# One decoder layer on eight cores: PSUM results for norms, query rests and maxima, a strided clip, and new orders on every engine

### Which function is being tuned?

```python
# self-attention (x: 16 x 112 x 256)
scores = jnp.where(causal, (x @ Wq) @ (x @ Wk).T / 16, -jnp.inf)
v = x @ Wv
h = layer_norm(softmax(scores) @ v + v) * gamma + beta
x = layernorm(x + h @ Wfc + bfc)
# cross-attention (context: 16 x 375 x 192), 16 heads
attn = jnp.clip(jnp.einsum('bhqd,bhkd->bhqk', q, k) * scale, -10000.0, 10000.0)
attn = jax.nn.softmax(attn, axis=-1)
attn = jnp.where(jnp.any(jnp.isnan(attn)), 1.0 / Nkv, attn)
x = layernorm(x + jnp.einsum('bhqk,bhkd->bqhd', attn, v) @ Wo + bo)
# feed-forward; fp4_linear rounds x and w in blocks of 16, then multiplies
h = silu(fp4_linear(x, w_gate)) * fp4_linear(x, w_up)
x = layernorm(x + fp4_linear(h, w_down))
```

### What does the change do?

The residual sums of all norms are written back into the PSUM bank of the product, and the norm reads that bank and writes SBUF. The rests of the queries and the negated maxima are kept in PSUM too (the maxima in column 376 of their score banks, the one behind the floor column). The clip writes a tile of its own, with 125 columns out of every 128. The NaN replacement is folded into scale and bias of the copy that adds the value bias. Sequence 0 has its own steps up to its queries, with banks of its own, and the lists of all engines are in a new order: among others, the absolute values of the weights are taken in halves and at other pairs, and the sum, root and norm of sequence 0 stand between pairs. The diff is cut to its core.

```diff
         qslots = sb("qslots", [N, NB, H, SLOTS, HD], BF16)
-        qrest = hs
...
-        nmx, shift = sb("nmx", [N, HEADS]), sb("shift", [N, HEADS])
-        soft = sb("soft", [N, PROBS, 2, NKF])
+        shift = sb("shift", [N, HEADS])
+        soft, clipped = sb("soft", [N, PROBS, 2, NKF]), sb("clipped", [N, 2, 2, KC, 128])
         prob = [sb(f"prob{i}", [KP, KC, G * N]) for i in range(ROOMY)]
-        nanmask = sb("nanmask", [128, 1], I32)
+        nanmask, keep, abias = sb("nanmask", [128, 1], I32), sb("keep", [128, 1]), sb("abias", [128, DK, NB])
...
         gate_bank, up_bank = ((0, 2), (4, 6)), ((1, 3), (5, 1))
 
-        q_at = (bank[0][0:N, 0:D], bank[2][0:N, 0:D])
-        mean_at = bank[2][:, 508:512]
+        q_at = (bank[0][0:N, 0:D], bank[6][0:N, 0:D])
+        x1T_bank = (bank[1], bank[7])
+        mean_at = bank[0][:, 508:512]
+        value_banks = ((4, 5), (7, 6))
+        hT_bank = (bank[0], bank[1])
+        pT_at = (bank[3][0:N, T:T + N], bank[2][0:N, 0:N])
...
+
+        def clipped_of(g):
+            return clipped[:, g // 2 % 2, g % 2, :, 0:KP]
 
...
                 sp.dma_start(to[:], of).then_inc(keys_in, 16)
             sp.dma_start(rows[:].rearrange("p r d -> p (r d)"), rows_in.partition_broadcast(N)).then_inc(x_in, 16)
             sp.dma_start(x_nat[:], x_own).then_inc(x_in, 16)
+            sp.dma_start(wfc[:], Wfc).then_inc(late_in, 16)
             sp.dma_start(raw[0][:], w_gate).then_inc(ffn_in[0], 16)
             sp.dma_start(bq_row[:], bq_in).then_inc(bq_read, 16)
-            sp.dma_start(wfc[:], Wfc).then_inc(late_in, 16)
             sp.dma_start(xwq[:], xWq).then_inc(cross_in, 16)
             sp.dma_start(raw[1][:], w_up).then_inc(ffn_in[1], 16)
+            stack_keys(0, 0, 1)
             sp.dma_start(xwo[:], xWo).then_inc(out_in, 16)
             load_scan(0)
-            stack_keys(0)
-            load_scan(1, 2, 3)
+            stack_keys(0, 2)
+            load_scan(1)
             sp.dma_start(raw[2][:], w_down).then_inc(ffn_in[2], 16)
-            load_scan(4)
-            stack_keys(1)
-            load_scan(5, 6, 7, 8, 9, 10)
+            load_scan(2)
+            stack_keys(1, 0, 1)
+            load_scan(3)
+            stack_keys(1, 2)
+            load_scan(4, 5, 6, 7, 8, 9, 10)
...
-            keys(1, 0)
-            means()
-            keys(1, 1)
-
...
 
+            keep_warm(2, bank[7])
+            turn_hs(0)
+            keys(1, 0)
+            project_hs(0)
+            turn_hs(1)
+            means()
+            keys(1, 1)
+            project_hs(1)
+            turn_x1(0)
             queries(0)
-            queries(1)
-            scan_keys()
-            values(1)
-            scan_queries()
+            values(0, 0)
+            turn_x1(1)
+            values(0, 1)
             turn_queries(0, 0)
             turn_queries(0, 1)
+            values(0, 2)
...
+                    if done == 0:
+                        pe.wait_ge(nan_read, 1)
+                    elif done == 2:
+                        pe.wait_ge(x2_ok, 1)
                     else:
-                        pe.wait_ge(exp_ok, (HEADS - 2, HEADS)[n // 2])
+                        pe.wait_ge(w_kept, done)
...
             scores(10)
             turn_soft(16, 17)
             heads_of(3)
-            turn_gate_up(0, 0)
+            scan_values(9, 10)
 
             scores(11)
             turn_soft(18, 19)
-            turn_gate_up(0, 1)
+            turn_gate_up(0, 0, 1)
 
             scores(12)
             turn_soft(20, 21)
@@ -642,40 +660,39 @@
 
             scores(13)
             turn_soft(22, 23)
-            pe.wait_ge(att_ok, 1)
-            turn_gate_up(0, 2)
+            turn_att(0)
 
             scores(14)
             turn_soft(24, 25)
-            turn_att(0)
+            project_att(0)
             heads_of(5)
 
             scores(15)
             turn_soft(26, 27)
-            project_att(0)
 
             turn_soft(28, 29)
+            turn_gate_up(0, 2)
             heads_of(6)
-            turn_gate_up(1, 0, 1)
+            turn_gate_up(1, 0)
 
             turn_soft(30, 31)
-            turn_gate_up(1, 2)
+            turn_gate_up(1, 1, 2)
+            heads_of(7)
             turn_x2(0)
-            heads_of(7)
             gate(0, 0)
+            turn_heads(1)
             up(0, 0)
-            turn_heads(1)
+            turn_att(1)
             gate(0, 1)
+            project_att(1)
             up(0, 1)
             turn_down(0, 1, 2)
-            turn_att(1)
-            project_att(1)
-            keep_warm(2, bank[6])
             turn_hidden(0, 0)
-            turn_hidden(0, 1)
             turn_x2(1)
+            keep_warm(2, bank[4])
             gate(1, 0)
             up(1, 0)
+            turn_hidden(0, 1)
             gate(1, 1)
             up(1, 1)
...
-            def magnitude(w):
-
-                act.wait_ge(w_grid, CUTS * (w + 1))
-                nc.scalar.activation(magnitudes[w][:, :], wt0[w % 2][:], ACT.Abs, scale=STEP).then_inc(w_abs, 1)
+            def magnitude(w, *halves):
+
+                for half in halves:
+                    part = slice(half * WCOLS // 2, (half + 1) * WCOLS // 2)
+                    act.wait_ge(w_grid, CUTS * w + CUTS // 2 * (half + 1))
+                    nc.scalar.activation(magnitudes[w][:, part], wt0[w % 2][:, part], ACT.Abs, scale=STEP).then_inc(w_abs, 1)
...
                     if p >= PROBS:
-                        act.wait_ge(soft_ps, 2 * (p - PROBS + 1))
+                        act.wait_ge(clip_ok, 2 * (p - PROBS + 1))
...
             def att_turned(b):
                 act.wait_ge(aT_ps, b + 1)
+                act.wait_ge(nan_ok, 1)
                 for k in range(DK):
-                    last = nc.scalar.activation(attT[b][:, k, :], bank[a_bank[b]][:, k * N:(k + 1) * N], ACT.Identity, bias=bvT[:, k:k + 1])
+                    last = nc.scalar.activation(attT[b][:, k, :], bank[a_bank[b]][:, k * N:(k + 1) * N], ACT.Identity, scale=keep[:, 0:1], bias=abias[:, k, b:b + 1])
                 last.then_inc(aT_cp, 1)
...
             weights(0)
+            magnitude(0, 0)
             weights(1)
-            queries_kept(1, 1)
             weights_turned(0)
+            queries_high(1)
+            magnitude(0, 1)
             weights(2)
             weights_turned(1)
-            magnitude(1)
+            queries_kept(1, 0)
             weights(3)
             weights_turned(2)
+            queries_kept(1, 1)
+            values_out(1, 1)
             weights(4)
             weights_turned(3)
+            values_out(1, 0)
             weights(5)
             weights_turned(4)
             weights(6)
             weights_turned(5)
             weights(7)
             weights_turned(6)
+            magnitude(1, 0)
             weights(8)
             weights_turned(7)
+            magnitude(1, 1)
             weights(9)
             weights_turned(8)
             weights(10)
             heads_sum(0)
-            gate_up_kept(0, 0)
             weights_turned(9)
             weights(11)
-            gate_up_kept(0, 1)
+            gate_up_kept(0, 0, 1)
             weights_turned(10)
-            magnitude(2)
             weights(12)
             weights_turned(11)
+            magnitude(2, 0)
             weights(13)
-            gate_up_kept(0, 2)
+            att_turned(0)
             weights_turned(12)
+            magnitude(2, 1)
             weights(14)
-            att_turned(0)
             weights_turned(13)
             weights(15)
             nc.scalar.activation(silu_table[:, :], clampc[:, :], ACT.Silu)
             weights_turned(14)
+            gate_up_kept(0, 2)
             x_magnitude(0)
+            gate_up_kept(1, 0)
             weights_turned(15)
-            gate_up_kept(1, 0, 1, 2)
+            gate_up_kept(1, 1, 2)
+            x2_turned(0)
             heads_sum(1)
-            x2_turned(0)
             silu(0, 0)
...
             down_kept(0)
             down_kept(1)
             down_kept(2)
-            att_turned(1)
-            hidden_magnitude(0, 0)
+            x_magnitude(1)
+            hidden_turned(0, 0)
...
+            def moments(src, st, mv, b, var_ok):
+
+                dve.wait_ge(ln_step, steps.next())
+                nc.vector.bn_stats(st[:, b, :], src).then_inc(ln_step, 1)
+                dve.wait_ge(ln_step, steps.next())
+                nc.vector.bn_aggr(mv[:, b, :], st[:, b, :]).then_inc(var_ok, 1)
+
+            def normed(to, src, mv, rstd, b, root_ok, done):
+
+                dve.wait_ge(root_ok, b + 1)
+                nc.vector.tensor_scalar(to[:, b, :], src, mv[:, b, 0:1], rstd[:, b:b + 1], ALU.subtract, ALU.mult).then_inc(done, 1)
 
...
+
+            def hs_moments(b):
+                at = bank[b][0:N, 0:D]
                 dve.wait_ge(pv_ps, b + 1)
-                nc.vector.scalar_tensor_tensor(out=hs[:, b, :], in0=bank[b][0:N, 0:D], scalar=row[:, 2, b:b + 1], in1=vs[:, b, :],
```

(147 more changed lines are left out.)

179 lines of the change are left out of this document (78 added, 101 removed).

### Where does the old version spend its time?

The page is one execution under the profiler, slowest core; times in us unless marked ns, Lnnn a source line. Parts: engine busy times, 40 slices in busy tenths (PEclk is TensorE's granted clock), DMA queues, the critical chain, the costliest instruction groups (busy, mean ns, idle before and its releaser), DMA issues.

```text
span 150.6 us, 1877 instructions; the slowest of 8 cores (147.0 to 150.6 us)
## 1 busy us (share of the span) xinstructions
PE 107.0 (71%) x632; PEld 72.8 (48%) x638; DVE 95.9 (64%) x181; ACT 60.3 (40%) x135; POOL 74.7 (50%) x106
## 2 busy tenths in 40 slices
PE   6599893999767452974997885791797330899960
PEld 2198562767655222843676653580554310457440
DVE  1003799696989953899586898994025379018861
ACT  3010533146388008853368975536213521212210
POOL 7994063661449999999920199581000042100222
PEclk9968999699999955598579999568579995559997
DMA  5899969999999809100000000000000000000001
GB/s 85 233 248 295 396 188 116 123 287 410 171 124 190 274 15 350 55 0 0 0 4 0 0 0 0 4 0 0 0 0 0 0 4 0 0 0 2 0 29 32
DMA packets 5499, 13.69 MB, mean 91 GB/s; under 512 B 753, under 2 KB 2642, under 8 KB 5490
## 3 DMA queue, kind: packets, MB, share of 16 engines
q1 hardware_dynamic: 5490, 13.58, 37.0%
HBM read 11.04 MB, written 0.23 MB: 75 GB/s over the span
## 4 chain that ended last, share of the span: by engine, by line
PE 37%; DVE 30%; POOL 12%; ACT 9%; issue 5%; DMA 4%; POOLq 0%; SPq 0%; ACTq 0%; DVEq 0%
PE ps L287 31%; PE ps L290 6%; DVE soft L1027 5%; DVE nmx L1016 4%; DMA wqk<-in_Wqk 4%; DVE shift L1022 3%; POOL wt L1247 3%; POOL wt L1250 3%; DVE vs L940 3%; POOL wt L1225 2%; DVE hs L940 2%; ACT soft L777 2%; POOL wt L1244 1%; DVE raw L906 1%; ACT wdT L695 1%
## 5 line engine op out<-in xcount | busy, mean ns | idle before, releaser
L1027 DVE TENSOR_SCALAR soft<-soft 112x375 f32<-112x375 f32 x32 | 20.9, 658 | 3.9 <-ACT soft L777 3.9
L290 PE MATMUL ps<-ident,soft 112*125 112x112 f32 x96 | 18.1, 321 | 7.4 <-DVE soft L1027 6.7
L290 PEld LDWEIGHTS ps<-ident,soft 112*125 112x125 f32 x96 | 16.0, 229 | 10.9 <-issue 8.3
L777 ACT ACTIVATE soft<-ps,shift 112x376 f32<-112x376 f32 x32 | 16.7, 580 | 9.0 <-DVE shift L1022 8.7
L1016 DVE TENSOR_REDUCE nmx<-ps 112x2 f32<-112x750 f32 x16 | 14.9, 930 | 4.6 <-PE ps L287 4.4
L1225 POOL TENSOR_TENSOR wt<-raw,fsc 112x352 f32<-112x352 f32 x3 | 2.5, 825 | 29.8 <-DVE raw L906 29.8
L695 ACT COPY prob<-ps 125x336 f32<-125x336 f32 x32 | 13.2, 456 | 4.6 <-PE ps L290 4.5
L287 PE MATMUL ps<-kst,qst 97*112 97x376 bf16 x32 | 8.9, 367 | 6.6 <-ACT soft L777 4.3
L1078 DVE TENSOR_TENSOR raw<-raw,ps 112x352 f32<-112x352 f32 x4 | 2.1, 522 | 15.3 <-PE ps L287 15.2
L1225 POOL TENSOR_TENSOR wt<-raw,wsc 128x352 f32<-128x352 f32 x12 | 9.4, 805 | 3.4 <-DVE wsc L922 3.4
L1225 POOL TENSOR_TENSOR raw<-wt,wsc 128x352 f32<-128x352 f32 x12 | 9.3, 800 | 0.0
(11 more groups left out here) (161 smaller groups left out, 248.9 us busy)
## 6 DMA issues: line engine op xcount, KB each, us to landing
scan<-in_scan SPq DMA_DIRECT2D x8, 500.5 KB, 8.8
kst<-kparts SPq DMA_DIRECT2D x12, 188.0 KB, 8.4
kparts<-in_scan SPq DMA_DIRECT2D x2, 500.5 KB, 5.1
raw<-in_w_gate SPq DMA_DIRECT2D x1, 704.0 KB, 11.6
raw<-in_w_up SPq DMA_DIRECT2D x1, 704.0 KB, 12.4
raw<-in_w_down SPq DMA_DIRECT2D x1, 704.0 KB, 13.6
cT<-in_ctxT SPq DMA_DIRECT2D x1, 562.5 KB, 9.7
wqk<-in_Wqk SPq DMA_DIRECT2D x1, 512.0 KB, 6.0
```

The lines of the kernel that those rows point to most:

```text
L290: return nc.tensor.transpose(o, i, idt)
L777: nc.scalar.activation(soft_of(g), score_bank(g)[0:N, 0:NKF], ACT.Exp, bias=shift[:, g:g + 1]).then_inc(exp_ok, 1)
L1027: nc.vector.tensor_scalar(soft_of(g)[:, 0:NK], soft_of(g)[:, 0:NK], 1.0, soft_of(g)[:, NK:NKF], ALU.min, ALU.max).then_inc(clip_ok, 1)
```

### What were the times without the change?

| what | before |
|---|---|
| time, median of 2 runs | 153.61 us (153.57 to 153.65) |
| profiled execution, its own time | 152.36 us |
| profiled execution, span of the slowest core | 150.6 us |
| TensorE matmul busy | 107.0 us (71%) |
| VectorE busy | 95.9 us (64%) |
| ScalarE busy | 60.3 us (40%) |
| GpSimd busy | 74.7 us (50%) |
| granted TensorE clock, mean, slowest core | 0.835 |

### What happened to the run time?

New time over old: 1.034, so slower.

The change made the kernel slower. It took 159.04 us (median of 11 runs, 156.65 to 160.18) beside 153.39 us for the kernel before (median of 10), with a ratio of 1.034 and a 95% interval of 1.027 to 1.041. In some executions of each kernel part of the cores run longer, mostly at a lower granted clock; medians of times hold them, ratios leave them out, and the profile after comes from one of them (160.09 us; the median of its cores' spans is 154.4 us, against 152.4 to 153.7 in undisturbed ones).

A forecast was written before the change was run, and what follows sets the result against it. Bounds: the in-order ring of VectorE, ScalarE and TensorE over 16 pairs, and serial chains on both sides. 6 + 2.6 + 4 + 3 + 5 + 3 - 5 - 2 (the last for TensorE's lower clock) = 16.6 us off 153.6: 137 us, range 130 to 147.

The forecast's parts named there:

- The 6 us for ScalarE's idle time: In the ring: ScalarE's 7.58 us idle ahead of the second weight's absolute value holds back ready exponentials; moving it later frees about 6 us.
- The head's 3 us: At the head: running sequence 0 ahead of sequence 1 should give 3 us more.
- the 5 us for the end of sequence 0: Stretch from sequence 0's norm at 98.17 to its heads' copy at 106.79, now mostly inside the ring: 5 us gained.
- GpSimd's late root: Between pairs 13 and 14: sequence 0's root waits behind the third weight's rounding, so its norm can stop the ring: 5 us lost.
- every gain turns into a wait: Strongest opposite case: GpSimd's root and key transfers queued behind the weights hold the ring; time stays at 154 us.
- The contention: VectorE's SBUF operations stretch while GpSimd works; PSUM operands and strided clips save 2.6 us at the head, 4 on the path.
- sequence 1's tail: Behind the ring: sequence 1 waits 17 us from the copy to its norm at 124.05; turns placed earlier take 3 us off.
- The key transfers: Ring: key transfers queued behind the weights might, with GpSimd's root, hold it until gains become waits; time stays at 154 us.

### Why was the prediction wrong?

The prediction was 137 us with 130 to 147; measured were 159.0 us, a ratio of 1.034. The sum had six gains and two losses. By stages, it put a gain of 5.6 us on the head, ahead of the ring of 16 pairs of heads, 8 on the tail behind it, and 3 net on the ring. Head and tail gained 6.4 and 10.6 us, and the ring lost 22.8. Two steps failed. The 6 us for ScalarE's idle time came to about 1. And the work that was moved from head and tail into the ring was priced at nothing there. What made the kernel slower than before is one stop in that ring, which had been forecast as a loss.

**The main cause.** ScalarE's absolute value of the second weight was moved from the turned pair 1 to pairs 6 and 7. GpSimd, which rounds the weight from it, then sat idle for 17.4 us and did the rounding late. It waited 6.0 us more for the absolute values of the third weight, and no run tells the two weights apart. It takes the root of sequence 0's variance behind the third weight's rounding. VectorE waited 6.2 us for that root, and since its norm now stands between pairs 13 and 14, ScalarE and TensorE stopped for about 7 us. With the absolute values put back earlier, the median core's last VectorE instruction came at 146.0 us in place of 152.1, and with 146.3 in the kernel before. With them put back and the norm behind the ring as well, the ratio to the kernel before was 1.001 (0.995 to 1.007), so lifting this stop is enough to undo the loss of 3.4%. It explains the loss and not the missing gain: with the absolute values put back the ring still took 17 us more than before, as much as head and tail had won.

**The failed step: "Its later place frees about 6 us."** The prediction read 7.58 us of ScalarE's idle time ahead of the absolute value as loss for the ring. But VectorE set the pace there: it was busy for 30.5 of the first half's 34.6 us, and its list shows the stop as one wait of 2.5 us on six cores and 3.9 on two. With only that move made in the kernel before, VectorE was idle for the same 4 us of the first half, which fell by 5.4 us and the second grew by 5.6. Both follow the contention, which moved with GpSimd's later work: clips and shifts shrank by 4.9 us in the first half and stretched in the second, on core 0 the clips from 533 to 769 ns in the mean and the shifts from 456 to 772. The ratio was 0.993 (0.988 to 0.999): 6 us were forecast and about 1 came. There GpSimd's 8.5 us of slack ahead of the third weight took up the delay. In the changed kernel, where the norm stands in the ring and the third weight's absolute value is later too, taking both absolute values earlier brought 6.1 us.

**The other failed step: what moves into the ring costs nothing there.** The head's 3 us and the 5 us for the end of sequence 0 were counted as gains, with no term for the same work between the pairs. Of the ring's 22.8 us, the stop takes about 6.5 and VectorE's early steps for the end of sequence 0 take 4.0, both in the second half. The first half grew by 10.3 us, and only the part of sequence 1's queries was found there.

**GpSimd's late root, forecast at 5 us of loss.** GpSimd's root of sequence 0 was expected to stop the ring from behind the third weight's rounding. The mechanism was named and the size was near, 6 us. It was entered as a deduction beside the 6 us gain for the absolute values, though the one move makes both; and the way to the other side, "every gain turns into a wait", put its end at 154 us.

**The contention, 2.6 us at the head and 4 us on the path.** VectorE's operations between SBUF tiles, which stretch while GpSimd works, were expected to stop doing so with a PSUM operand or a strided output. The mechanism held. The norm that took 3.02 us takes 0.54 with a PSUM source, the shifts 148 ns each time, and the clips 595 with no stretched one. VectorE's busy time fell by 12.6 us. The Trainium skill, in "SBUF — State Buffer", section "Who interferes with whom", says that a VectorE `tensor_scalar` in a mode with two ports contends with GpSimd for a shared port pair, and one outside such a mode with at most one SBUF input does not; the traces agree, with 383 to 1172 ns before and 589 to 599 after for the clips, if it is the strided output that takes them out of such a mode, which no run tested by itself. In "VectorE: DVE Perf Modes", section "Why PSUM operands drop a tier", it says that a PSUM operand rules that mode out; the norm agrees, 0.54 us steadily in place of 0.41 at best and 3.11 at worst. In the ring the gain did not reach the end, because VectorE waited instead: 16.4 us for scores on the slowest core, against 4.4 before.

**Sequence 0 ahead, 3 us more at the head.** The head gained 6.4 us in all, near the 5.6 of both terms. What was missed is where the rest of sequence 1 goes. Its queries, its values and the scales of two weights in place of one now lie between the pairs. TensorE's busy time in the ring's first half grew from 24.8 to 34.1 us, and the half by 10.3. The clock, 0.70 in place of 0.75, is the smaller part: with the same orders up to there and a clock of 0.78 the half still grew by 7.1 us. With the queries of sequence 1 put ahead of the ring, the stretch from the first to the third maximum fell from 7.8 to 4.2 us, and the NaN sum behind pair 8 came 1.6 us sooner, less than two profiles of the same orders can differ by. How the rest splits between values, scales and the clock was not settled: with the values' products narrowed to 8 columns one pair was 1.6 us shorter, and the next 2.1 us longer, at a granted clock of 0.52 in place of 0.92.

**The end of sequence 0 in the ring, 5 us, and sequence 1's tail, 3 us.** Together 8 us were forecast, and the tail fell by 10.6. The 5 us were read from a stretch that ends with a copy at 106.79 us, taken for that of sequence 0's heads; it is sequence 1's, and sequence 0's stands at 80.66 in the kernel before, inside the ring. That the tail's total came near the forecast is then in part luck. But VectorE takes the heads of sequence 0 and their residual sum before TensorE has made them, and waits 5.1 and 2.9 us with the whole ring. Put one pair later each, the second half of the ring fell by 4.0 us. The prediction had no term for it.

The key transfers, the other danger that the prediction named, held nothing up that the waits show.

With the absolute values earlier, these steps a pair later and the queries ahead, the changed kernel took 150.9 us (4 runs, 147.6 to 152.9) beside 153.4 for the kernel before (7 runs, 152.7 to 153.8), without an interval. So there is probably something to gain in the change once its orders are right; what each part of it brings was not measured.

### What carries over to other kernels?

Idle time is worth what the engine that sets the pace loses by it, here 2.5 to 3.9 us and not 7.6; read it from that engine's waits. And an instruction that feeds another engine is not free to be moved later: before moving it, follow the engine that it feeds to the next point where somebody waits for that one, here 50 us later. Work that leaves the head or the tail for the ring has to be priced again in the ring, by the list of each engine that it joins. Where a ring of engines works in program order, each step set between its rounds belongs one round behind the point at which its input is surely made, and a step that hangs on a second engine's queue must be priced by all that stands ahead of it in that queue. When an experiment takes work away from TensorE, read the granted clock of the next stretch before reading the time.

### What did the runs show of the hardware?

A clip of 375 values whose output skips 3 of every 128 columns took 589 to 599 ns, however busy GpSimd was. With a contiguous output, written over its input, it took 383 at best and 1172 at worst. The best case became slower by 200 ns and the mean faster by 63; whether the stride does it or the other tile was not separated. GpSimd gained as well: four subtractions of 128x352 for the first weight took 4.05 us before and about 3.6 after.

Less work on TensorE went with slower work behind it. When eight products were cut from 256 columns to 8, the next stretch held 21 matmuls with 5.18 us of busy time at a granted clock of 0.53, where 19 had taken 3.06 us at 0.91. All eight cores stayed between 0.50 and 0.57 there; without the cut two of eight did.
